# Two orders on VectorE and ScalarE, and the place of the seventh value product on TensorE, in a fused attention and feed-forward kernel

**Profile.** How to read it: one execution, slowest core, us unless ns; L and a number is a source line. 1 busy time by engine, 2 the same in 40 slices (tenths; PEclk the granted TensorE clock), 3 DMA queues, 4 the chain that set the end, 5 groups by cost and what they waited for, 6 DMA issues and landing times.

```text
span 170.3 us, 7412 instructions; the slowest of 8 cores (169.5 to 170.3 us)
## 1 busy us (share of the span) xinstructions
PE 157.0 (92%) x3140; PEld 141.1 (83%) x3140; DVE 137.2 (81%) x367; ACT 118.9 (70%) x300; POOL 62.9 (37%) x76
## 2 busy tenths in 40 slices
PE   5999889978999998999899998999899999989892
PEld 5998778767898897989798997989798999878691
DVE  6589969697999769898689769798789766899853
ACT  8655946857597776977697876968687778943350
POOL 5598364432513263134514262134605250320200
PEclk9999999999999999999999999999999999999999
DMA  4882000020000000210013000300010000101011
GB/s 126 237 247 71 4 4 4 6 65 0 4 0 4 8 2 2 92 39 4 0 34 99 4 0 4 123 6 4 0 62 9 4 0 4 65 4 64 0 64 63
DMA packets 6849, 6.51 MB, mean 38 GB/s; under 512 B 928, under 2 KB 6816, under 8 KB 6816
## 3 DMA queue, kind: packets, MB, share of 16 engines
q1 hardware_dynamic: 6816, 6.03, 11.6%
HBM read 3.93 MB, written 2.10 MB: 35 GB/s over the span
## 4 chain that ended last, share of the span: by engine, by line
PE 72%; DVE 16%; issue 5%; ACT 5%; POOL 1%; POOLq 0%; DVEq 0%; ACTq 0%
PE bank L1114 18%; PE bank L1123 13%; PE bank_scores L1218 6%; PE bank_y L1123 5%; PE bank_y L1254 4%; PE bank_y L1242 4%; PE bank_kv L1197 4%; PE bank_kv L1144 3%; PE bank L1153 3%; PE bank L1285 2%; DVE stats L764 2%; PE bank L1181 2%; DVE xr_lo L905 2%; DVE yn L839 1%; PE bank L1131 1%
## 5 line engine op out<-in xcount | busy, mean ns | idle before, releaser
L521 ACT ACTIVATE v_pair<-bank 32x128 f32<-32x128 f32 x120 | 32.7, 272 | 2.7
L357 POOL TENSOR_TENSOR rstd<-ve,minus_half 128x2 f32<-128x2 f32 x15 | 12.3, 823 | 45.5 <-DVE ve L773 45.4
L364 POOL TENSOR_TENSOR q_par<-phi_q,par_mask 128x1024 f32<-128x1024 f32 x8 | 15.5, 1941 | 12.8 <-DVE phi_q L801 12.0
L514 ACT ACTIVATE v_state<-bank 32x512 f32<-32x512 f32 (+3 forms) x32 | 16.2, 580 | 2.2 <-PE bank L1123 2.1
L387 POOL TENSOR_TENSOR state<-kv_run,pair_mask 128x544 f32<-128x544 f32 x15 | 17.2, 1146 | 1.2
L383 POOL TENSOR_TENSOR kv_run<-kv_raw,kv_run 128x136 f32<-128x136 f32 x13 | 6.9, 530 | 25.9 <-ACT kv_raw L501 20.8
L1114 PE MATMUL bank<-xT_hi,w_hi 128*128 128x256 f32 x64 | 14.4, 305 | 1.4 <-DVE xT_lo L793 1.4
L1218 PE MATMUL bank_scores<-q_par,phi_k 32*32 32x64 f32 x1024 | 13.9, 222 | 0.5 <-issue 0.5
L1218 PEld LDWEIGHTS bank_scores<-q_par,phi_k 32*32 32x32 f32 x1024 | 11.2, 103 | 2.8 <-issue 1.0
L1114 PE MATMUL bank<-xT_hi,w_lo 128*128 128x256 f32 x64 | 12.8, 281 | 0.0
L1114 PE MATMUL bank<-xT_lo,w_hi 128*128 128x256 f32 x64 | 12.7, 280 | 0.0
(11 more groups left out here) (195 smaller groups left out, 448.1 us busy)
## 6 DMA issues: line engine op xcount, KB each, us to landing
x_sb<-in_L_attn_x_dram SPq DMA_DIRECT2D x8, 256.0 KB, 3.8
out_dram<-out_sb SPq DMA_DIRECT2D x7, 256.0 KB, 2.2
w_nat<-in_L_attn_W_q_dram SPq DMA_DIRECT2D x1, 256.0 KB, 3.8
w_nat<-in_L_attn_W_k_dram SPq DMA_DIRECT2D x1, 256.0 KB, 6.1
w_nat<-in_L_attn_W_v_dram SPq DMA_DIRECT2D x1, 256.0 KB, 7.2
w_nat<-in_L_attn_W_o_dram SPq DMA_DIRECT2D x1, 256.0 KB, 7.6
w_nat<-in_L_ffn_W_r_dram SPq DMA_DIRECT2D x1, 256.0 KB, 7.8
w_nat<-in_L_ffn_W_k_dram SPq DMA_DIRECT2D x1, 256.0 KB, 8.0
```

What stands on the lines that cost most here:

```text
L357: g.tensor_tensor(out[:, :], ve[:, :], minus_half[:, :], ALU.pow).then_inc(signal, 1)
L364: g.tensor_tensor(q_par[:, m % 2].rearrange("p b g r q -> p (b g) r q"), phi_q[:, :, :].rearrange("p b (g q) -> p (b g) q", q=CHUNK).unsqu ...
L514: a.activation(v_state[rows, m % 2, :, c, :, 0:DH], heads[rows], ACT.Copy).then_inc(v_ready, 1)
L521: a.activation(v_pair[key_rows(slot, c), m % 2, c].rearrange("p t b r s w -> p (t b) r s w")[:, :, :, slot, 0:DH], pairs[c * CHUNK:(c + 1) ...
```

**Old kernel.**

| | before |
|---|---|
| time, median of 3 runs | 172.25 us (172.17 to 172.41) |
| the profiled execution | 171.98 us; span of the slowest core 170.3 us |
| busy, share of the span | PE 92%, DVE 81%, ACT 70%, POOL 37% |
| chain of waits, by engine | PE 72%, DVE 16%, issue 5%, ACT 5%, POOL 1% |
| granted TensorE clock | 0.997 to 1.0 on all cores |
| DMA | mean 38 GB/s |

**Reference program.**

```python
def attn(x, W_q, W_k, W_v, W_o):        # 16 heads of 16, causal, linear attention
    q, k, v = x @ W_q.T, x @ W_k.T, x @ W_v.T        # split into heads
    phi_q, phi_k = elu(q) + 1, elu(k) + 1
    # chunked form of: y_i = sum_(j<=i) (phi_q_i . phi_k_j) v_j / clip(sum_(j<=i) phi_q_i . phi_k_j)
    y = (inter + intra) / clip(z_inter + z_intra, 1e-6)
    return y @ W_o.T
def ffn(x, W_r, W_k, W_v, mu_r, mu_k):
    x_prev = x shifted by one token
    xr = mu_r * x + (1 - mu_r) * x_prev
    xk = mu_k * x + (1 - mu_k) * x_prev
    return sigmoid(xr @ W_r.T) * (square(relu(xk @ W_k.T)) @ W_v.T)
x = x + attn(layernorm(x), ...)
x = x + ffn(layernorm(x), ...)
```

**Change tried.** On VectorE `rest_xr(i - 2)` goes ahead of the second tile's `normalise(i - 1, 1)`, and `rest_x(i + 1)` ahead of `normal2(i - 1)`; ahead of the loop `rest_x(2)` goes ahead of `residual1(0)`. On ScalarE `round_x(i + 1)` goes ahead of `copy_sums(2 * i)`, and ahead of the loop `round_x(2)` goes ahead of the second group of `values_for_pairs`; in the last iteration `copy_sums` goes ahead of that group. At the end TensorE does the seventh macro's value product between the two tiles' `turn_x2_last`, and then keys and gate tile by tile; VectorE and ScalarE follow that order. No operation is added or left out.

```diff
--- before.py
+++ after.py
@@ -642,9 +642,9 @@
             keys_by_token(1)
             round_y(0)
             copy_sums(2)
-            values_for_pairs(1, (0, 1))
+            values_for_pairs(1, (0,))
             round_x(2)
-            values_for_pairs(1, (2,))
+            values_for_pairs(1, (1, 2))
             copy_sums(3)
             values_for_pairs(1, (3,))
             keep_x2T(0)
@@ -663,11 +663,15 @@
                 values_for_state(i)
                 keys_by_token(i)
                 half_sigmoid(i - 2)
-                values_for_pairs(i, (0, 1))
-                copy_sums(TILES * i)
+                values_for_pairs(i, (0,))
                 if i + 1 < MACROS:
+                    values_for_pairs(i, (1,))
                     round_x(i + 1)
-                values_for_pairs(i, (2, 3) if i == LAST else (2,))
+                    copy_sums(TILES * i)
+                    values_for_pairs(i, (2,))
+                else:
+                    copy_sums(TILES * i)
+                    values_for_pairs(i, (1, 2, 3))
                 keep_x2T(i - 1)
                 if i < LAST:
                     values_for_pairs(i, (3,))
@@ -682,7 +686,6 @@
                 keep_x2T_last(t)
             for t in range(TILES):
                 relu_square_last(t)
-            for t in range(TILES):
                 half_sigmoid_last(t)
 
         @block.vector
@@ -1022,9 +1025,9 @@
             rest_y(0)
             f_low(0)
             keep_f(FV)
+            rest_x(2)
             residual1(0)
             statistics2(0)
-            rest_x(2)
             normal2(0)
             mask_scores(1, 1)
             f_high(1)
@@ -1037,10 +1040,10 @@
                     f_low(1)
                 mix(i - 2, mu_r_sb, xr, xr_hi_ready, xr_ready)
                 feature_map(i, q_exp, q_relu, phi_q, q_raw_ready, (q_par_ready,), phi_q_ready)
+                rest_xr(i - 2)
                 normalise(i - 1, 1)
                 if i + 1 < MACROS:
                     statistics1(i + 1)
-                rest_xr(i - 2)
                 feature_map(i, k_exp, k_relu, phi_k, k_raw_ready, (pe_ktok,), phi_k_ready)
                 rest_y(i - 1)
                 if i + 1 < MACROS:
@@ -1054,9 +1057,9 @@
                 residual1(i - 1)
                 statistics2(i - 1)
                 mask_scores(i, 0)
-                normal2(i - 1)
                 if i + 1 < MACROS:
                     rest_x(i + 1)
+                normal2(i - 1)
                 mask_scores(i, 1)
                 gate(i - 2)
                 if i == LAST:
@@ -1076,12 +1079,13 @@
             residual1_last(1)
             normal2_last(0)
             normal2_last(1)
-            for t in range(TILES):
-                time_shift_last(t)
-                mix_last(t, mu_k_sb, xk, pe_fk, xk_ready)
+            time_shift_last(0)
+            mix_last(0, mu_k_sb, xk, pe_fk, xk_ready)
+            mix_last(0, mu_r_sb, xr, pe_r, xr_ready)
+            time_shift_last(1)
+            mix_last(1, mu_k_sb, xk, pe_fk, xk_ready)
             gate(LAST - 1)
-            for t in range(TILES):
-                mix_last(t, mu_r_sb, xr, pe_r, xr_ready)
+            mix_last(1, mu_r_sb, xr, pe_r, xr_ready)
             residual(LAST - 1)
             for t in range(TILES):
                 gate_last(t)
@@ -1463,12 +1467,11 @@
             project_out_last(1)
             ffn_gate(LAST - 1)
             turn_x2_last(0)
-            turn_x2_last(1)
             pe.wait_ge(act_k_ready, LAST)
             whole_by_token(tokens(bank_y[:, :]), f_t[:, FV - FR], act_k).then_inc(pe_fo, 1)
+            turn_x2_last(1)
             for t in range(TILES):
                 ffn_keys_last(t)
-            for t in range(TILES):
                 ffn_gate_last(t)
             for t in range(TILES):
                 ffn_values_last(t)
```

**Forecast.** TensorE was taken to set the time in the steady loop, its chain of waits running through its matmuls at full clock. The terms -2.9 + 1.1 + 0.35 - 0.2 = -1.65 us gave 170.6 us from 172.25, range 169.5 to 171.8 us.

**Effect.** The edit cost 3.2% of the run time.

| | before | after |
|---|---|---|
| time, median | 172.22 us (172.17 to 172.41, 4 runs) | 177.86 us (176.89 to 178.24, 4 runs) |
| ratio after to before | | 1.0317, 95% interval 1.0275 to 1.0359: slower |
| span of the profiled execution, slowest core | 170.3 us | 176.2 us |
| granted clock by core, profiled execution | 0.997 to 1.0 | 0.980 to 0.990 |

What follows compares the result with a forecast made beforehand.

Steps and rivals of the forecast that it cites:

- Moved into that gap the rest (0.69 us) delays nothing: VectorE, idle 1.23 us ahead of the second denominator: xr's rest fits there, so TensorE's four waits go, -2.9 us.
- The second norm's transposes: Steady loop: x's rest ahead of the second norm puts its transposes about 0.3 us behind the scores, four macros, +1.1 us.
- The wait for xr's rest: Steady loop, TensorE: the gate's product waits 0.71 us for xr's rest, four times; all go, -2.9 us.
- Start and end: Start: 0.55 us won, then y transposes held back about 0.9 us, net +0.35 us; end: value product fills wait, -0.2 us.
- The strongest rival: ScalarE paces the macro, transposes wait 0.7 us, third macro's 0.9 us stays: about 173.1 us; chance of slower 0.08.

**Why the prediction was wrong.**

The forecast was 170.6 us, faster by 1.65 us. The time was 177.86 us against 172.22 before, slower by 5.6 us (ratio 1.032, interval 1.0275 to 1.0359).

**The step that failed: "Moved into that gap the rest (0.69 us) delays nothing".** The gap on VectorE was real, 1.23 us of idle time. But the duration of 0.69 us came from a place where the rest started ahead of GpSimd's next instruction. The gap lies right behind phi_q (the queries' feature map), and phi_q is also what releases GpSimd's product of q_par (phi_q times a mask), 1.89 us long. Side by side with it, and started just after it, xr's rest took 2.33 to 2.43 us in each of six iterations. Behind it on VectorE stand the denominators of the attention output, which TensorE's transposes of that output (the y transposes) need.

The main cause is this collision of VectorE with GpSimd; what else the change does makes the kernel faster. With GpSimd made to wait for xr's rest, and every other order as in the changed kernel, the rest took 0.69 us and the kernel 169.79 us. With xr's rest put back alone it took 171.13 us. With only that move made in the kernel before it took 178.47 us (one run).

The Trainium skill, SBUF — State Buffer, § Who interferes with whom, says that a VectorE instruction with two SBUF inputs contends with a GpSimd instruction that reads SBUF; the same page, § Summary: rules for kernel authors, says that of the two the second to issue is blocked until the first is done. The trace agrees: GpSimd's product started 0.02 us ahead in iteration i = 2, and xr's rest ended 0.55 us after it. That it is the second SBUF input that matters was not tried by itself; the trace of before fits it, as the next fence shows.

The trace of before showed this ahead of the loop and in five of the loop's six iterations, in lines of the timeline that the forecast did not use:

```profile
25.74 1.89 POOL L364 TENSOR_TENSOR q_par<-phi_q,par_mask 128x1024 f32<-128x1024 f32 x1
...
26.38 1.80 DVE L801 SCALAR_TENSOR_TENSOR phi_k<-k_exp,k_relu 128x512 f32<-128x512 f32 x1
...
90.72 0.69 POOL L357 TENSOR_TENSOR rstd<-ve,minus_half 128x2 f32<-128x2 f32 x1 [5.12 <-DVE ve L773]
...
97.72 1.11 POOL L387 TENSOR_TENSOR state<-kv_run,pair_mask 128x544 f32<-128x544 f32 x1
...
98.07 1.43 DVE L888 SCALAR_TENSOR_TENSOR xr<-shift,mu_r_sb,x2T 128x256 f32<-128x256 f32 x2
...
100.19 1.89 POOL L364 TENSOR_TENSOR q_par<-phi_q,par_mask 128x1024 f32<-128x1024 f32 x1 [1.36 <-DVE phi_q L801]
...
101.55 0.25 DVE L835 RECIPROCAL rden<-den 128x16 f32<-128x16 f32 x1
101.83 0.42 DVE L839 TENSOR_TENSOR yn<-bank_y,rden 128x256 f32<-128x256 f32 x1
...
103.32 0.69 DVE L905 TENSOR_TENSOR xr_lo<-xr,xr_hi 128x512 fp32r<-128x512 f32 x1
...
103.48 1.08 POOL L357 TENSOR_TENSOR rstd<-ve,minus_half 128x2 f32<-128x2 f32 x1 [1.41 <-DVE ve L773]
```

Beside the very product q_par, phi_k, which reads two SBUF operands, took 1.80 us instead of 0.69 and ended 0.55 us after it. The two operations that make xr read two SBUF operands each; started inside GpSimd's product of the state they took 1.43 us, and 0.88 us (at 42.98) with GpSimd idle. The reciprocal (one SBUF input) and yn (one of its two inputs in PSUM) started inside GpSimd's 1.89 us and kept their usual 0.25 and 0.42 us. And at 103.32 xr's rest itself started 0.16 us ahead of GpSimd's inverse roots: it kept its 0.69 us, and theirs became 1.08 instead of 0.69. So an instruction of the kind that is stretched was moved from a place where it starts first to one where GpSimd does.

**What the stretched rest cost.** In the first iteration of the loop (i = 2) the y transposes waited 2.93 us instead of 0.40. Nothing of this was hidden: the stretch from the second norm's first transposes up to them took 10.14 us instead of 7.28. With GpSimd made to wait it took 8.41, so 1.13 us of the 2.86 came with the new order and 1.73 us, as much as xr's rest grew (2.42 for 0.69), with the collision. In each of the four periods that follow, the wait for xr's rest went, but 0.6 to 0.7 us of waits for yn and 0.25 us for the second norm came, and a period took 19.20 us instead of 18.97; with the collision away it took 18.29. So the largest part of what the collision costs is in the steady loop: of the 8.6 us between the spans with and without it (176.2 and 167.6 us), 3.65 lie in these four periods, 1.73 in the wait of i = 2 and 2.67 in the half clock behind that wait.

**A term that the sum lacked: the clock.** After the wait of 2.93 us the slowest core worked on at a granted clock of 0.50 (1.2 GHz), and the next stretch, from the y transposes to the first scores, took 7.98 us instead of 5.30 (6.57 to 6.81 us on the other cores). With matmuls of no use put into the wait the clock stayed at 1.0, the stretch took 5.30 or 5.31 us on every core, and the kernel 176.10 us instead of 177.86. So 1.8 of the 5.6 us are the clock's; the y transposes started no earlier.

**The second norm's transposes: right.** They were to come some 0.3 us late, behind the scores, in each of four macros, since x's rest now stands ahead of the norm. With the collision away they waited 0.36 us, and from the first norm's transposes of the macro to them it took 3.23 us instead of 2.96.

**The wait for xr's rest: right in kind, too small.** The wait of the gate's product for it, four times, was to go. It was put at 0.71 us a macro, the idle time of the matmuls. From the y transposes to the gate's product TensorE took 1.31 us before and 0.36 us with the collision away, so it was 0.95 us, which is also the idle time of the weight loads in the kernel before:

```profile
PEld bank L1123 <- DVE xr_lo L905: 3.8, 4, 1.0
```

That is 0.24 us more in each of four macros, and with it the forecast of 170.6 us would have been near 169.6. With the collision away 169.79 us were measured.

**Start and end: right only with the collision away.** The first second-norm transposes were to come 0.55 us earlier and came 0.57 us earlier, counted from the first y transposes. The stretch to the y transposes of i = 2 was to grow by about 0.9 us, and without the collision it grew by 1.13; with it, it grew by 2.86. The end was to win 0.2 us and won 0.14 to 0.21. The transposes of the last tile's second norm come right behind the value product, without the wait of 0.42 us that they had before:

```profile
165.39 1.89 PE L1142 MATMUL bank_y<-f_t,act_k 128*128 128x256 f32 x8
...
167.12 0.38 PE L1358 MATMUL bank_scores<-ident,xn 128*128 128x128 f32 x2
```

**The strongest rival was the wrong one.** It let ScalarE pace the macro, so that the gain of the loop was lost at the second norm's transposes, and gave 173.1 us. Nothing in the sum or in the rivals asked what GpSimd did at the place where the moved instruction would run.

**What to carry to other kernels.**

An idle stretch of one engine is free only for an instruction that no other engine holds up there. Before an instruction is priced at its old duration, look at what the timeline shows on GpSimd at the new place, and which of the two starts first, above all for VectorE instructions that read two SBUF operands: here 0.69 us became 2.4. If the order is worth having, let GpSimd wait for the short instruction first; that one wait turned 177.86 us into 169.79.

A wait of TensorE is better read as the difference between starts, or at its weight loads (0.95 us here), than at the idle time of its matmuls (0.71 us). And a new wait may be followed by a stretch at the lower clock: here, behind a wait of 2.9 us, it cost 1.3 to 2.7 us more, by core.

**What the runs showed of the hardware.**

- GpSimd's product of 128x1024 elements (1.89 us) and a VectorE subtraction of two SBUF operands of 128x512 elements, started 0.01 to 0.12 us after it, do not share time: the subtraction ended about 0.55 us after the product, at 2.33 to 2.43 us instead of 0.69. Its record on VectorE counts as busy throughout, so that VectorE's busy share rose from 81% to 85%.
- Who starts first decides who is long. Started 0.16 us ahead of GpSimd's inverse roots, the same subtraction kept 0.69 us, and they took 1.08 us instead of 0.69.
- A second operand in SBUF is not the only way to be held up. In the kernel after, on four of eight cores, a VectorE cast with one SBUF operand ran into GpSimd's product q_par ahead of the loop and took 2.11 or 2.12 us instead of 0.42:

```profile
26.20 2.11 DVE L744 CAST f_hi<-f_t 128x512 fp32r<-128x512 f32 x1
...
37.48 0.42 DVE L744 CAST f_hi<-f_t 128x512 fp32r<-128x512 f32 x1
```

- The same wait of 2.9 us didn't lower the clock alike on all cores. With only xr's rest moved, seven cores had a mean granted clock of 0.98 to 0.99, and one kept 1.0; their spans were 174.1 us for that one and up to 176.8 us for the others. In the four executions of the kernel after, none, one, two and two cores kept 1.0, with spans of 173.5 to 174.0 us, and the others had spans of up to 176.4 us.
